# One buffer for attend's and the shared expert's weights: both shared halves split in the first two batches, then loaded during the last batch

## What was changed

Attend's wk, wq and wv and the shared expert's weights now live in one buffer of three slots, `weight_slots`, laid out as matrix first and high or low part second. All four halves of jobs 16 and 17 are split in batches 0 and 1, two extra halves each, and none in batches 14 and 15. SyncE loads the split shared weights in eight transfers into the slots, between its work of batch 14 and that of batch 15, once the last batch's v projection is done. The four loads by GpSimd at the start of route are gone; TensorE waits there on the semaphore of the new loads.

```diff
--- before.py
+++ after.py
@@ -65,7 +65,7 @@
     return instruction
 
 
-def stage_attend(nc, T, keep):
+def stage_attend(nc, T, keep, slots, shared_w_loaded):
 
 
 
@@ -86,7 +86,8 @@
             return ctx.enter_context(nc.semaphore(name))
 
 
-        wk, wq, wv, wo = (sb(n, [P, 2, C, D], F32R) for n in ("wk", "wq", "wv", "wo"))
+        wk, wq, wv = (slots[:, n, :, :, :] for n in range(3))
+        wo = sb("wo", [P, 2, C, D], F32R)
         wg = sb("wg", [P, C, 16])
         ident = sb("ident", [P, P])
         ones = sb("ones", [P, HEAD_DIM])
@@ -166,16 +167,14 @@
 
             own = [(i, 0), (i, 1)]
             if isinstance(i, int) and i < 2:
-                return own + [(HEADS, i)]
-            if isinstance(i, int) and B - 2 <= i < B:
-                return own + [(HEADS + 1, i - (B - 2))]
+                return own + [(HEADS + e, i) for e in range(SHARED_PARTS)]
             return own
 
         def nth_half(i):
 
             if isinstance(i, int) and i < 2:
-                return 3 * i
-            return 2 * i + 2 + (min(i - (B - 2), 2) if isinstance(i, int) and i >= B - 2 else 0)
+                return (2 + SHARED_PARTS) * i
+            return 2 * i + 2 * SHARED_PARTS
 
         def pick(ap, i, *more):
             if isinstance(i, int):
@@ -212,6 +211,20 @@
                     load(x_res[:], pick(tokens, i), x1_ready, ST * i, res_loaded)
                 store(pick(xn2_dram, j), xn2[:], xn2_ready, ST * (j + 1), xn2_kept)
                 store(pick(T["xn2_t"], j), xn2_t[:], xn2t_ready, ST * (j + 1), xn2t_stored)
+
+            def load_shared_weights():
+
+                sp.wait_ge(v_done, ST * B)
+                sp.wait_ge(part_stored, 32 * nth_half(2))
+                for m in range(3):
+                    for part, source in enumerate((T["w_high"], T["w_low"])):
+                        dst = slots[:, m, part, :, :].rearrange("p c d -> p (c d)").bitcast(F32)
+                        for e in range(SHARED_PARTS):
+                            start, end = max(m * C * D, e * W), min((m + 1) * C * D, (e + 1) * W)
+                            if start < end:
+                                sp.dma_start(dst[:, start - m * C * D:end - m * C * D],
+                                             source.bitcast(F32)[HEADS + e][:, start - e * W:end - e * W]
+                                             ).then_inc(shared_w_loaded, 16)
 
             staged = [probs[:, n, :, :, :].rearrange("p t h s -> p (t h s)").rearrange("p (c d) -> p c d", c=C)
                       for n in range(2)]
@@ -255,6 +268,7 @@
             with sp.Fori(2, B - 2) as i:
                 body(i)
             body(B - 2, ahead2=False)
+            load_shared_weights()
             body(B - 1, ahead2=False, more=False)
             back_stores(B - 1, None)
             for e in range(B, HEADS):
@@ -877,7 +891,7 @@
             for cc in range(2):
                 channels = slice((2 * half + cc) * P, (2 * half + cc + 1) * P)
                 last = split_products(nc, up_ps[:, half, which, cc, :],
-                                      [(w[:, 0, which, c, channels], w[:, 1, which, c, channels],
+                                      [(w[:, which, 0, c, channels], w[:, which, 1, c, channels],
                                         x_t[:, buffer, 0, c, :], x_t[:, buffer, 1, c, :]) for c in range(C)])
             last.then_inc(up_done, 1)
 
@@ -886,7 +900,7 @@
         at_least(pe, summed, ST * n)
         for t in range(ST):
             tile = slice(t * P, (t + 1) * P)
-            split_products(nc, down_ps[:, t, :], [(h_t[:, 0, c, tile], h_t[:, 1, c, tile], w[:, 0, 2, c, :], w[:, 1, 2, c, :])
+            split_products(nc, down_ps[:, t, :], [(h_t[:, 0, c, tile], h_t[:, 1, c, tile], w[:, 2, 0, c, :], w[:, 2, 1, c, :])
                                                   for c in range(C)]).then_inc(down_done, 1)
 
     def tensor_step(pe, n, buffer):
@@ -984,7 +998,7 @@
     return steps
 
 
-def stage_route(nc, T, keep, plan, shared_w, batches):
+def stage_route(nc, T, keep, plan, shared_w, shared_w_loaded, batches):
 
 
 
@@ -1056,7 +1070,6 @@
         scores_ready, step, made, counted, places_ready, places_split, lane_hot_ready, block_hot_ready, pairs_summed = (
             sem(n) for n in ("sigmoid_ready", "dve_step", "route_consts", "counted", "places_ready", "places_split",
                              "lane_hot_ready", "block_hot_ready", "pairs_summed"))
-        shared_w_loaded = sem("shared_w_loaded")
         chosen_ready, constants_zeroed = sem("chosen_ready"), sem("constants_zeroed")
         block = ctx.enter_context(nc.Block())
 
@@ -1074,10 +1087,6 @@
 
         @block.gpsimd
         def _(pool):
-            for part, source in enumerate((T["w_high"], T["w_low"])):
-                dst = shared_w[:, part, :, :, :].rearrange("p m c d -> p (m c d)").rearrange("p (e w) -> p e w", e=SHARED_PARTS)
-                for e in range(SHARED_PARTS):
-                    pool.dma_start(dst[:, e, :], source[HEADS + e]).then_inc(shared_w_loaded, 16)
             nc.gpsimd.memset(all_ones[:], 1.0).then_inc(made, 1)
             nc.gpsimd.memset(earlier[:], 1.0).then_inc(constants_zeroed, 1)
             for out, pattern, lane_step in ((lanes[:], [[1, P]], 0), (blocks[:], [[1, BLOCKS]], 0),
@@ -1100,7 +1109,7 @@
 
         @block.tensor
         def _(pe):
-            pe.wait_ge(shared_w_loaded, 16 * 2 * SHARED_PARTS)
+            pe.wait_ge(shared_w_loaded, 16 * 2 * 4)
             shared.tensor_step(pe, 0, 0)
             pe.wait_ge(made, ROUTE_CONSTS)
             pe.wait_ge(chosen_ready, 1)
@@ -1677,12 +1686,14 @@
     ):
         plan = {"place": place, "weight": weight, "table": table, "token": token}
         keep = {"tiles": NT, "blocks": BLOCKS}
-        with nc.sbuf_tensor("logits_all", [P, NT, HEADS], F32) as logits, ExitStack() as ctx:
+        with (
+            nc.sbuf_tensor("logits_all", [P, NT, HEADS], F32) as logits,
+            nc.sbuf_tensor("weight_slots", [P, 3, 2, D // P, D], F32R) as shared_w,
+            nc.semaphore("shared_w_loaded") as shared_w_loaded,
+        ):
             keep["logits"] = logits
-            stage_attend(nc, T, keep)
-
-            shared_w = ctx.enter_context(nc.sbuf_tensor("shared_weights", [P, 2, 3, D // P, D], F32R))
-            stage_route(nc, T, keep, plan, shared_w, B - last)
+            stage_attend(nc, T, keep, shared_w, shared_w_loaded)
+            stage_route(nc, T, keep, plan, shared_w, shared_w_loaded, B - last)
             stage_experts(nc, T, keep, plan)
             stage_combine(nc, T, keep, plan, shared_w, last)
```

## What the kernel has to compute

```python
def sparse_norm(scores, nbias):
    t = relu(scores + nbias[0]); t = t * t
    return t / (t.sum(-1, keepdims=True) + 1e-32)

# attention, on layernorm(x) and ctx
scores = einsum('bqhd,bshd->bhqs', rq, rk) / sqrt(32), masked by -1e32
x = x + einsum('bhqs,bshd->bqhd', sparse_norm(scores), rv) @ Wo.T

# experts, on layernorm(x)
g = silu(einsum('th,efh->tef', x, w1_e)); u = einsum('th,efh->tef', x, w3_e)
routed = einsum('tef,ehf,te->th', g * u, w2_e, combine)
shared = silu(x @ w1_s.T) * (x @ w3_s.T) @ w2_s.T
out = x_residual + routed + shared
```

## Where the time went without the edit

| | before |
|---|---|
| time, median of 3 runs | 1963.78 us (1962.54 to 1964.86) |
| profiled execution, span from first to last instruction | 1958.6 us |
| mean granted TensorE clock | 0.949 |
| TensorE matmuls busy | 1762.5 us (90%) |
| VectorE busy | 1212.9 us (62%) |
| ScalarE busy | 759.1 us (39%) |
| GpSimd busy | 719.1 us (37%) |

### Its profile

The page is one execution under the profiler, slowest core; times in us unless marked ns, Lnnn a source line. Parts: engine busy times, 40 slices in busy tenths (PEclk is TensorE's granted clock), DMA queues, the critical chain, the costliest instruction groups (busy, mean ns, idle before and its releaser), DMA issues. The chain is left out here.

```text
span 1958.6 us, 37683 instructions
## 1 busy us (share of the span) xinstructions
PE 1762.5 (90%) x11140; PEld 1457.2 (74%) x11141; DVE 1212.9 (62%) x1893; ACT 759.1 (39%) x1164; POOL 719.1 (37%) x892
## 2 busy tenths in 40 slices
PE   5888999999999999667985999999999999997992
PEld 4677777887778877456974788888888888877982
DVE  4687777777777777399961444444444444445876
ACT  3656666666666666311111222222222222221110
POOL 2344333333333333208911222222222222207776
PEclk8999999999999999678997999999999999998996
DMA  4355454444454544441213555555556445538987
GB/s 158 124 207 196 174 176 162 162 162 162 166 174 175 175 150 181 184 182 44 87 54 118 180 197 206 180 172 174 172 186 224 172 172 172 180 143 310 312 275 225
DMA packets 104521, 343.82 MB, mean 176 GB/s; under 512 B 12544, under 2 KB 14592, under 8 KB 99072
## 3 DMA queue, kind: packets, MB, share of 16 engines
q1 hardware_dynamic: 77216, 211.87, 30.5%
q0 software_dynamic: 27232, 131.09, 20.0%
HBM read 610.30 MB, written 132.12 MB: 379 GB/s over the span
## 5 line engine op out<-in xcount | busy, mean ns | idle before, releaser
L63 PE MATMUL up_ps<-expert_weights,rows_t 128*128 x1728 | 469.2, 409 | 11.0 <-DMA expert_weights<-weights_low 10.3
L63 PEld LDWEIGHTS up_ps<-expert_weights,rows_t 128*128 128x128 f32 x1728 | 305.8, 190 | 66.1 <-issue 15.5
L1371 POOL DMA_INDIRECT rows<-xn_rows,token_of_place x144 | 145.5, 1010 | 223.0 <-PE rows_ps L1407 192.2
L63 PE MATMUL down_ps<-expert_weights,hidden_t 128*128 x864 | 222.4, 392 | 1.0 <-DVE hidden_t L1521 1.0
L730 DVE TENSOR_TENSOR probs<-probs,bound 128x1024 f32<-128x1024 f32 x128 | 175.4, 1402 | 67.6 <-ACT probs L548 65.7
L63 PE MATMUL attend_scores<-q_diag,k_t 128*128 128x512 f32 x768 | 200.1, 412 | 1.3 <-ACT probs L548 1.3
L63 PEld LDWEIGHTS down_ps<-expert_weights,hidden_t 128*128 128x128 f32 x864 | 158.6, 188 | 41.3 <-issue 1.3
L302 POOL TENSOR_TENSOR o_t<-o_all,o_t 128x256 fp32r<-128x256 f32 x64 | 47.0, 734 | 354.9 <-ACT o_t L577 354.9
L63 PEld LDWEIGHTS attend_scores<-q_diag,k_t 128*128 128x128 f32 x768 | 148.3, 198 | 33.1 <-issue 2.2
L297 POOL TENSOR_TENSOR expert_part_low<-expert_part,expert_part_high 128x1536 fp32r<-128x1536 f32 x36 | 144.8, 4022 | 75.2 <-ACT expert_part_high L582 75.2
L1602 POOL DMA_INDIRECT picked_rows<-sorted_y,place_of x128 | 145.6, 1138 | 71.8 <-issue 38.7
(11 more groups left out here) (189 smaller groups left out, 2978.2 us busy)
## 6 DMA issues: line engine op xcount, KB each, us to landing
expert_weights<-weights_high POOLq DMA_DIRECT2D x144, 1536.0 KB
expert_weights<-weights_low POOLq DMA_DIRECT2D x144, 1536.0 KB
sorted_y<-result SPq DMA_DIRECT2D x144, 256.0 KB, 2.1
expert_part<-in_w_experts SPq DMA_DIRECT2D x36, 768.0 KB, 6.4
weights_high<-expert_part_high SPq DMA_DIRECT2D x36, 768.0 KB, 3.3
weights_low<-expert_part_low SPq DMA_DIRECT2D x36, 768.0 KB, 4.0
ctx_in<-in_ctx_t SPq DMA_DIRECT2D x16, 512.0 KB, 3.8
x_in<-in_x SPq DMA_DIRECT2D x16, 512.0 KB, 6.1
```

The source lines that it names most:

```text
L63: instruction = nc.tensor.matmul(out, left, right, start=(first and n == 0 and k == 0), stop=(last and n == len(pairs) - 1 and k == 2))
L1371: pool.indirect_dma_start(rows[:, b % 4, :], None, xn2_rows, bass.IndirectOffsetOnAxis(ap=plan["token"][:, b:b + 1], axis=0), bounds_check ...
```

## On the chip

The kernel now needs 0.68% more time.

| | before | changed |
|---|---|---|
| time, median | 1964.32 us (1962.54 to 1965.59) | 1976.72 us (1973.33 to 1980.38) |
| span of the profiled execution | 1958.6 us | 1972.3 us (time of that execution: 1973.93 us) |

The changed kernel is slower: the medians lie 12.4 us apart, and the ratio is 1.0068 with a 95% interval of 1.0046 to 1.0091.

A forecast was written before the change was run, and what follows sets the result against it. ScalarE's in-order work was taken to carry attend from batch to batch, TensorE close behind in load. 1963.8 + 22.8 (seams) - 4.1 (half removed between batches 14 and 15) - 0.5 (shared-weights wait) = 1982 us, range 1970 to 1990.

The forecast's parts named there:

- The price of the seams: Attend, seams 0/1 and 1/2: the second extra half's cast waits for its load, ScalarE slips about 11.4 us each, +22.8 us.
- The extra half taken out between batches 14 and 15: Attend, between batches 14 and 15: its 1.48 us cast and the 2.64 us wait for the next load go, -4.1 us.
- The extra half taken out at the very end: Last batch of attend: its extra half lies beside the tail of the residual and the gate, so removing it is worth nothing.
- The 6.3 MB in the last batch: Last batch of attend: the shared weights now loaded there meet only transfers with slack, 0 us, an estimate.
- The wait of 21.88 us for the shared weights: Behind attend: TensorE's wait goes, but VectorE's choice of experts leaves at most 2 us; taken as -0.5 us.

## Afterwards

### Why the prediction was right in its direction and range, and what it mis-sized

The forecast was 1982 us, between 1970 and 1990, 18 us slower; measured were 1976.7 us, 12.4 us slower. In what follows a half is one 128x1536 piece of weights that is split in the attention stage (attend), an extra half is one of the four of the shared expert, a seam is the passage from one batch to the next, and a batch is measured from its first Relu to that of the next.

**The main cause of the loss: a second extra half in front of a Relu.** In batches 0 and 1 ScalarE now has two extra casts of the shared weights at the end of its body. The second can run only when the one buffer has gone through cast, GpSimd's subtract and a new load. ScalarE stands idle for 9.57 us, and the next batch's first Relu comes at 107.60 us instead of 96.53. Batches 0 and 1 take 58.4 and 63.2 us instead of 47.4 and 51.8: +22.4 us. When the same four halves were split one in each of the first four batches, with all else of the change kept, the wait was gone and the kernel took 1965.5 us against 1961.3 us before, 0.25% and not 0.68%. The Trainium skill, page "PSUM — Partial Sum Buffer", section "Engine vs sequencer instructions", has it that ScalarE, VectorE and GpSimd work through their queues strictly first in, first out. The trace agrees: the Relu starts 1.38 us after the start of the late cast and never ahead of it, though its scores were finished at 97.4 us, 10 us before.

No run kept two extra halves in a batch and moved the second cast behind the Relu, so that its place, and not only the number of halves, makes the loss is read from the trace. SyncE's queue slips with it: the next load of tokens leaves at 112.11 us instead of 101.11. That load does not hold the batch up: it lands at 119.0 us and is first read at 135.32.

**The price of the seams: right, then partly given back.** The forecast took 11.4 us for each of two seams, 22.8 us, from the distance of two casts in the trace before (95.16 to 106.53). Measured were 11.0 and 11.4 us. Its account of that stretch was loose in two places, neither of which enters the sum: ScalarE does two Relus, the cast of the context and two Squares there, not one Square, and TensorE is not close behind ScalarE in load but well ahead (46.7 against 32.2 us busy in batch 1). What it missed is batch 2, which took 50.15 us instead of 52.78, so that 19.8 us remained. These are the q projections of that batch, before and changed:

```profile
167.71 4.34 PE L63 MATMUL attend_banks<-xn_t,wq 128*128 128x256 f32 x24 [4.79 <-DVE xn_t L687]
188.85 3.10 PE L63 MATMUL attend_banks<-xn_t,weight_slots 128*128 128x256 f32 x24 [2.23 <-DVE xn_t L701]
```

Counted from the batch's first Relu (148.29 and 170.79) they start at 19.42 and 18.06 us, 1.4 us sooner, as ScalarE waited 0.94 us and not 2.21 for the batch's own first half. They run 1.2 us shorter, at a granted clock of 1.00 (2.4 GHz) and not 0.67, behind an idle time of 2.23 us and not 4.79. That makes the 2.6 us; why the half landed sooner stays open.

**The extra half taken out between batches 14 and 15: mis-sized.** The forecast counted the cast (1.48 us) and the wait behind it for the next load (2.64 us), 4.1 us. The last batch, from TensorE's first scores on, became 6.3 us shorter (59.13 us against 65.47). The step that was mis-sized is the count of engines: it counted ScalarE alone. Before, the batch's own first half was cast late. TensorE waited 1.29 us for the Relu behind that cast. GpSimd's subtract of the half ended 6 us after the statistics of batch 14 were ready (774.1), and only then came GpSimd's inverse deviation for them; so TensorE waited 2.87 us for the normalised tokens. In the changed kernel the subtract ended 0.6 us after the statistics (793.9), and the same transposes, at 798.93, had no wait. These are the lines, before:

```profile
776.59 3.48 POOL L297 TENSOR_TENSOR expert_part_low<-expert_part,expert_part_high 128x1536 fp32r<-128x1536 f32 x1 [7.51 <-ACT expert_part_high L582]
780.03 1.18 POOL L284 TENSOR_TENSOR var_eps<-mean_var,eps 128x2 f32<-128x2 f32 x1
...
777.67 3.01 PE L63 MATMUL attend_scores<-q_diag,k_t 128*128 128x512 f32 x12 [1.29 <-ACT probs L548]
783.55 1.11 PE L441 MATMUL attend_banks<-ident,xn 128*128 128x128 f32 x8 [2.87 <-DVE xn L672]
```

and changed:

```profile
790.95 3.52 POOL L311 TENSOR_TENSOR expert_part_low<-expert_part,expert_part_high 128x1536 fp32r<-128x1536 f32 x1 [7.55 <-ACT expert_part_high L596]
794.42 1.18 POOL L298 TENSOR_TENSOR var_eps<-mean_var,eps 128x2 f32<-128x2 f32 x1
```

Up to the start of the gate's matmuls these waits make 5.6 us (26.92 us from the first scores before, 21.31 in the changed kernel). The other 0.7 us is clock: the gate's 16 matmuls took 2.68 us and not 3.60. Two kernels with no extra half in batches 14 and 15, the one with the halves one by one and the one with only the split moved, took the same 21.31 us to that point but 56.19 us in all; the 2.9 us between their last batch and the changed kernel's go with the clock too: the last scores took 3.01 us there and 5.47 here. The extra half taken out at the very end was worth nothing, as forecast: from the start of the last output projection to the end of attend it is 18.73 us in both kernels.

**The 6.3 MB in the last batch cost nothing: right.** They stretched a load beside them from about 6 to 14.2 us, yet its cast had no wait. With these loads and the halves one by one, and without them and only the split moved, the last batch took the same 56.19 us.

**The wait of 21.88 us for the shared weights was worth nothing: right.** The forecast took 0.5 us for it. With the wait gone, TensorE waited 7.79 us for the split tokens and, one step of the shared expert later, 14.96 us for VectorE's choice of experts. The stage behind attend (route) took 214.0 us before, 214.8 us after; with the split moved but the weights loaded late again, TensorE waited 21.64 us and route took 213.5 us. With the 8.69 us sum on VectorE made twice, TensorE's wait grew to 23.44 us and route by 9.5 us: VectorE's chain sets the pace. The forecast had this chain start with attend's end; it starts when the first tokens of the shared expert are loaded and cast, 5.3 us after attend's end before and 6.4 us in the changed kernel. The small loss of 0.8 us in place of the forecast gain goes with that load, whose cast came 4.85 us after its issue in this execution and 3.7 to 3.9 us in the others.

Between the sum forecast (18.2 us) and the profiled execution (13.7) lie 4.5 us. Two mis-sized terms make 4.8 of them, 2.6 us given back in batch 2 and 2.2 us more gained in the last batch; the rest is the seams' 22.4 for 22.8, -0.1 in batches 3 to 14, route's +0.8 for -0.5, and -0.5 behind it. The step from 13.7 to the 12.4 us of the medians is inside the spread of the changed kernel's times (1973.3 to 1980.4).

### What to carry to other kernels

A long wait at the start of a stage says what TensorE met first, not what it would meet next: look up when the first result it needs from another engine is ready, and count only the difference. Work that goes through a single buffer has a period (here 11.4 us from cast to cast), and an in-order engine pays for all of it when two such pieces stand next to each other with nothing in between; spread them one to a batch, between other work. Even one such piece in front of a Relu is not free: here a batch that starts behind it takes some 52 us instead of 47, and the kernel with the pieces spread was still 0.25% slower than the one before. When a piece is taken away, ask on each engine it used who stood behind it.

### What the chip showed that was not expected

In the last batch the same order of TensorE's work, with the same waits of 1.11 and 1.39 us before it, got a different clock from one kernel to another. Busy time by stretch, the changed kernel and the kernel with only the split moved, 7 us each from just before the last scores of batch 15:

```profile
806.00:813.00 7.00, 7.00 (x31) 5.12 (x34) 2.62 (x3) 2.43 (x5) 0.73 (x1) 0.55 0.84 331
```

```profile
805.00:812.00 7.00, 5.48 (x51) 3.70 (x50) 5.17 (x6) 5.60 (x8) 1.53 (x2) 1.00 0.13 54
```

The granted clock was 0.55, close to the lower level of 1.2 GHz, in one and 1.00 (2.4 GHz) in the other; the 12 matmuls of the last scores took 5.47 and 3.01 us, and the whole batch 59.13 and 56.19 us. The same 12 matmuls in the three other kernels, the one with one half in each of four batches, the one with VectorE's sum made twice, and the one before:

```profile
796.49:799.50 3.01, 3.01 (x18) 2.23 (x21) 1.25 (x3) 1.63 (x4) 0.74 (x1) 1.00 1.02 397
```

```profile
810.54:815.78 5.24, 5.24 (x17) 3.86 (x21) 1.27 (x2) 1.60 (x3) 0.73 (x1) 0.54 0.85 334
```

```profile
793.68:798.98 5.30, 5.30 (x17) 3.85 (x21) 1.07 (x1) 1.30 (x2) 0.61 (x1) 0.53 0.00 0
```

The first two have the waits of 1.11 and 1.39 us as well; the kernel before has others. It is not the traffic: with the shared weights loading the clock was 1.00 in one kernel (DMA share 1.02) and 0.54 in another (0.85), and with no transfer at all it was 0.53 in the kernel before. So some 3 us of a profile can hang on the clock alone, which also bounds what one trace can say of a term of this size. Whether it explains the 7 us of spread of the changed kernel was not tried.

The eight loads of shared weights, with the transfers beside them, moved 370 GB/s on average from 783 to 812 us at a DMA share of 0.95, and no engine of that batch showed a wait for a transfer.
